# Attention logits in sets of eight array tiles

### What is the reference?

```python
q = rope((layernorm(x) @ Wq).reshape(32, 64, 32, 8), pos)
k, v = split(ctx @ Wkv)                       # k is turned by rope too
w = softmax(einsum('bqhd,bkhd->bhqk', q, k) / sqrt(8))
x = x + einsum('bhqk,bkhd->bqhd', w, v).reshape(32, 64, 256) @ Wout + bout
z = layernorm(x) * gamma + beta
logits = einsum('bnd,des->bnes', l2norm(z) * scale, l2norm(mu))
slot_in = einsum('bnd,bnes->besd', z, softmax(logits, over=e))
h = gelu(slot_in @ W1 + b1)                   # 16 experts of 128 slots
x = x + einsum('bsd,bns->bnd', h @ W2 + b2, softmax(logits, over=es))
```

### Which lines change?

The two calls for groups 0 and 1 and the two for groups 2 and 3 become two calls, one for each half, of all four groups. The matmuls stay the same; their order goes sequence by sequence over four groups instead of two. The wait for the k1 copies, which stood before the second half, stands before the first. All four banks are now filled at the end of the second call, and that call stands ahead of the third P transposes and of the QK projection.

```diff
-            def logits(t, g0, half):
-                if half:
-                    pe.wait_ge(k1_ready, t * 4 + 4)
-                else:
+            def logits(t, half):
+                if half == 0:
                     pe.wait_ge(q_ready, t + 1)
                     pe.wait_ge(k0_ready, t + 1)
+                    pe.wait_ge(k1_ready, t * 4 + 4)
                 for b in range(2):
-                    for g in (g0, g0 + 1):
+                    for g in range(GROUPS):
                         rows, cols = slice(32 * g, 32 * g + 32), slice(64 * b, 64 * b + 64)
                         m = mm(bank[g][cols, 256 * half:256 * half + 256].rearrange("p (j n) -> p j n", j=4),
                                qT[rows, half, cols], kT[rows, half, :, cols], start=True, stop=True)
...
                 if before:
                     transpose_p(s - 1, 1 - p, 0, more=after)
-                logits(s, 0, 0)
+                logits(s, 0)
                 if before:
                     transpose_p(s - 1, 1 - p, 1, more=after)
-                logits(s, 0, 1)
+                logits(s, 1)
                 if before:
                     transpose_p(s - 1, 1 - p, 2)
                 if after and before:
                     project_qk(s + 1)
-                logits(s, 2, 0)
                 if norms is not None:
                     mu_sums(s, norms)
                 if before:
                     transpose_p(s - 1, 1 - p, 3)
-                logits(s, 2, 1)
```

### What does the profiler show before the change?

How to read it: one execution, slowest core, us unless ns; L and a number is a source line. 1 busy time by engine, 2 the same in 40 slices (tenths; PEclk the granted TensorE clock), 3 DMA queues, 4 the chain that set the end, 5 groups by cost and what they waited for, 6 DMA issues and landing times.

```text
span 554.6 us, 14914 instructions
## 1 busy us (share of the span) xinstructions
PE 489.6 (88%) x5784; PEld 391.6 (71%) x5784; DVE 390.4 (70%) x861; ACT 305.0 (55%) x599; POOL 148.1 (27%) x248
## 2 busy tenths in 40 slices
PE   0676999998597969897999999999999999999995
PEld 0544766664465656565888888888888888888885
DVE  5787888994979897967566565756585657565653
ACT  1354556565354545651845685568555765576554
POOL 3429311234828290230131122112211121112100
PEclk9967999998789887998899999999999999999998
DMA  6500000004100100000000000000000000000000
GB/s 181 208 6 6 7 7 6 8 3 105 62 6 5 46 19 0 2 3 1 1 11 11 2 12 9 9 0 9 9 9 0 9 9 9 9 0 9 11 11 11
DMA packets 15731, 11.71 MB, mean 21 GB/s; under 512 B 7072, under 2 KB 15184, under 8 KB 15440
## 3 DMA queue, kind: packets, MB, share of 16 engines
q1 hardware_dynamic: 15696, 11.21, 6.7%
HBM read 9.11 MB, written 2.10 MB: 20 GB/s over the span
## 4 chain that ended last, share of the span: by engine, by line
PE 71%; DVE 18%; ACT 5%; issue 2%; DMA 1%; SPq 1%; POOL 0%; DVEq 0%; ACTq 0%
PE psum L944 14%; PE psum L945 12%; PE psum L946 12%; PE psum L1167 8%; PE psum L1182 6%; PE psum L994 4%; PE psum L1009 4%; DVE qkr L681 4%; PE psum L1023 4%; DVE rc L711 3%; PE psum L1043 2%; DVE mx L694 2%; DVE pb L699 2%; DVE pb L859 2%; ACT vb L494 2%
## 5 line engine op out<-in xcount | busy, mean ns | idle before, releaser
L562 ACT COPY mu_raw<-psum 128x384 f32<-128x384 f32 x96 | 41.1, 444 | 116.5 <-PE psum L1167 116.4
L837 DVE TENSOR_REDUCE es<-eb 128x4 f32<-128x512 f32 x64 | 42.8, 686 | 61.4 <-ACT eb L554 61.3
L477 ACT ACTIVATE pb<-pb 128x512 f32<-128x512 f32 x64 | 39.4, 632 | 67.8 <-DVE pb L699 67.8
L1167 PE MATMUL psum<-w_raw,eb 64*128 64x129 f32 x1024 | 68.5, 284 | 2.9 <-DVE w_raw L830 1.7
L1167 PEld LDWEIGHTS psum<-w_raw,eb 64*128 64x128 f32 x1024 | 62.4, 192 | 8.4 <-DVE pb L859 4.2
L347 POOL TENSOR_TENSOR sm<-sm,mhalf 128x1 f32<-128x1 f32 x16 | 8.8, 549 | 170.0 <-DVE sm L816 170.0
L1009 PEld LDWEIGHTS psum<-ident,pb 128*128 128x128 f32 x256 | 32.1, 159 | 29.8 <-issue 24.8
L1009 PE MATMUL psum<-ident,pb 128*128 128x128 f32 x256 | 47.4, 316 | 6.1 <-ACT vb L494 3.9
L944 PE MATMUL psum<-mun_h,xlT_l 128*128 128x512 f32 x128 | 52.2, 408 | 0.2 <-DVE xlT_l L823 0.2
L694 DVE TENSOR_REDUCE mx<-psum 128x8 f32<-128x512 f32 x64 | 41.0, 682 | 15.1 <-PE psum L994 15.1
L859 DVE TENSOR_TENSOR pb<-psum,rh 128x384 f32<-128x384 f32 x96 | 49.2, 513 | 3.3
(11 more groups left out here) (160 smaller groups left out, 1121.9 us busy)
## 6 DMA issues: line engine op xcount, KB each, us to landing
mu_raw<-in_L_ffn_mu SPq DMA_DIRECT2D x1, 2048.0 KB, 13.6
out<-w_raw SPq DMA_DIRECT2D x16, 128.0 KB, 1.7
xa<-in_x SPq DMA_DIRECT2D x1, 1536.0 KB, 9.4
ctile<-in_ctx SPq DMA_DIRECT2D x16, 64.0 KB, 1.8
w_raw<-in_L_ffn_W SPq DMA_DIRECT2D x2, 512.0 KB, 5.1
w_raw<-in_L_ffn_W SPq DMA_DIRECT2D x1, 1024.0 KB, 9.1
xa<-in_x SPq DMA_DIRECT2D x1, 512.0 KB, 3.6
mu_raw<-in_L_ffn_b SPq DMA_DIRECT2D x1, 512.0 KB, 3.0
```

The lines of the kernel that those rows point to most:

```text
L837: v.reduce_sum(es[:, 4 * c:4 * c + 4], eb[:, 4 * c:4 * c + 4, :], AX.X).then_inc(es_ready, 1)
L1167: m = mm(bank[HB[i % 3] + b][:, n * XC:(n + 1) * XC], eb[rows, e, :], xw[rows, e, :], start=True, stop=True)
```

### What were the times without the change?

| | us |
|---|---|
| median of three executions | 551.78 (546.32 to 552.67) |
| profiled execution | 556.49, span 554.6 |
| PE busy | 489.6 (88%) |
| DVE busy | 390.4 (70%) |
| ACT busy | 305.0 (55%) |
| L994 logits matmuls, busy | 46.6 |
| PE busy, 80 to 130 us | 45.23 of 50, granted clock 0.97 |
| DVE busy, 80 to 130 us | 43.47 of 50 |
| PE busy, 130 to 238 us | 89.19 of 108, granted clock 0.87 |
| DVE busy, 130 to 238 us | 91.75 of 108 |

### What was predicted before the run?

DVE was taken to pace the attention steps, with a loop around it nearly as long. Eleven steps at 0.25 us and four at 0.5 made 4.75, less about 1 in the last: 555.5 us, 8 times in 10 between 548 and 564.

### Did it help?

New time over old: 1.0105, so slower.

The changed kernel took 557.43 us (median of 23 runs, 553.92 to 561.84), the kernel before 552.55 (median of 23 runs, 546.32 to 557.19). Ratio 1.0105, 95% interval 1.0078 to 1.0131: 1% slower, about 5.8 us. A ratio leaves out executions more than 1.5% above the fastest of their kernel, so it can differ from the quotient of two medians.

A forecast was written before the change was run, and what follows sets the result against it.

The forecast's parts named there:

- A set of eight takes 0.62 us: Logits on PE: eight tiles run at once, about 0.62 us at full clock against 0.59 for four; PE saves 1.1 us a step.
- The first maximum starts 0.4 us late: DVE's first maximum in a full-clock attention step: begins near 117.2 instead of 116.77, as the first set awaits the k1 copies.
- 0.15 us of PE's saving counts: Before the V projection, which waits for P copies: only 0.15 us of PE's saving counts, so a step grows by 0.25 us.
- Eleven full-clock steps alike: Attention steps at full clock: eleven steps each grow by 0.25 us, with DVE setting the pace.
- The lower-clock steps grow by 0.5 us each: Four lower-clock steps: maximum 0.9 us later, part returned by two sets gone behind the QK projection; 0.5 us each.
- The last step costs 1 us less, its k1 copies being long done: Last attention step: k1 copies long done before the logits, so about 1 us comes off the summed 4.75 us.
- The clock held fixed: Attention steps: the sum counted eleven steps at 0.25 us and four at 0.5, with no term for a changed clock.
- The other side: DVE's 0.66 us gap absorbs its late start, six lower-clock steps keep 2 us each: 540 us; over 2% faster, chance 0.1.

### Why was the prediction right, and where it was not?

**The main cause.** The changed kernel took 557.43 us against 552.55 (ratio 1.0105) because the first logits set of each step waits up to 1.20 us for ACT's k1 copies, 14.2 us in all in its trace. Put ahead of the first set of the old kernel, this wait alone made it 2.9% slower (ratio 1.029); with six of the eight tiles of the first set issued without it, the changed kernel fell to 0.9954 of the time before. It costs in two ways. The loop grows: a plain step at full clock, one without the norms of mu, went from 11.38 to 11.90 us (the latter read with the same wait and four useless transposes in it, which left the other steps at full clock unchanged at 11.9 us). And PE stands idle ahead of dense work, after which it was granted the lower clock more often: with those four transposes in the wait the time fell to 0.9971 of that before, at a mean granted clock of 0.960, where the changed kernel had 0.942 and the kernel before, on the same chip as those four transposes, 0.947.

**The direction and the size.** The forecast was 3.75 us slower, 555.5 us, 548 to 564; measured were about 5.8 us by the ratio. Right in sign and range, somewhat short, and in part by luck: the wait was rightly named, but most terms of the sum came out otherwise, as follows.

**A set of eight takes 0.62 us: right.** 78.01 to 78.63 at full clock and 1.10 us at the lower, where a set of four took 0.59 and 1.06. The Trainium skill ("TensorEngine Tiling (Array Packing)", Key Properties) has tiles work independently of each other; the trace agrees, up to eight of 32 rows by 64 columns.

**The first maximum starts 0.4 us late: nearly right.** From the end of the k1 copies to the first maximum it was 1.58 us before (115.19 to 116.77), 2.0 in the forecast and 2.09 in the trace, with 0.43 us of DVE idle in front of it. That is 0.5 us later.

**0.15 us of PE's saving counts: wrong.** It was to come back before the V projection, since PE had been 0.15 us behind the P copies there. But now PE waits for these copies, and passing a wait took 0.15 us itself (84.07 to 84.22). From the first maximum to the next k1 copies' end it is 9.81 us, where it was 9.80. So a plain step grew by 0.5 us, not by 0.25.

**Eleven full-clock steps alike: wrong.** The four steps with the norms of mu were paced by PE, at 12.13 to 12.16 us from query copy to query copy. In three of them the sets of eight took this down to 11.90 or 11.91; the fourth took 12.35. Together that is a gain of 0.5 us that the forecast did not have. Of the later steps at full clock one grew by 0.22 us (14.02 to 14.24) and one not at all (12.54).

**The lower-clock steps grow by 0.5 us each: wrong.** The forecast moved their first maximum by 0.9 us and gave part back for the two sets that are gone. In the trace the four such steps did not grow: two fell by 0.6 and 0.7 us (14.22 to 13.58, 14.46 to 13.75), two stayed within 0.1. PE was busy for 1.9 us less in each of the two that fell. How long such a step takes hangs on how much of it is at the lower clock: in the second trace of the kernel before, the one of 14.46 us took 11.75.

**The last step costs 1 us less, its k1 copies being long done: wrong.** In the trace before they ran from 233.65 to 234.80, and the first set started under them at 234.06. The changed kernel waits 0.82 us there, the clock falls at 233.5, and the step takes 11.57 us instead of 9.77.

**The clock held fixed: wrong, and the largest miss.** The forecast left the lower clock where it had stood. In the trace it fell behind the new wait at 114 us, in a step that had been at full clock, and the step took 13.68 us instead of 11.46. With the last step these are 4.0 us. Against that, the kernel before has a fall at 126 us that is gone after, and the step with it took 22.46 us instead of 24.16, so within this one trace the stage as a whole is no longer than before (209.66 us; 210.92 and 208.64 before).

**How the loss divides.** This stays open; the executions give bounds only. The changed kernel's mean granted clock was 0.942, that of the kernel before 0.947 to 0.952 in the three groups of executions for which it is on record. In the kernel before, executions at 0.962 took 546.3 to 547.1 us and those at 0.942 took 556.5 to 557.6, some 0.5 us for each 0.001; in the changed kernel it was about 0.3. A loss of 0.005 to 0.010 is by that 1.5 to 5 us, an estimate. At the same 0.942 the changed kernel took 557.3 to 558.1 us, under 1 us more than the kernel before: there nearly all of the loss goes with the clock. But with the four useless transposes it took 550.9 to 553.0 us at 0.960 to 0.963, some 5 us more than the kernel before at 0.962: with a high clock the longer loop shows, though the added transposes may have a part in it. Where the clock falls changes from execution to execution.

**The other side.** The faster outcome supposed that DVE's gap would absorb the delay. The gap (DVE waiting for ACT's xT copy) shrank by about 0.1 us only, from 0.65 us to 0.52 to 0.56 in the steps with the norms of mu, and was 1.04 us in the plain step at 112 us: it hangs on the same loop through the V copies and moved with it.

### What carries over to other kernels?

Merging instructions into fuller sets also merges their waits: look at which operand comes last, and what engine time was hidden behind the half that did not need it. If one part must wait, issue the part that need not (here six of eight tiles) ahead of the wait. And price an idle stretch of TensorE by more than its length: what follows may run at the lower clock, so a wait ahead of dense work can cost more than the loop shows.

### What did the runs show of the hardware that was not expected?

- Stretches of the lower clock began behind waits of only 1.2 us, and at full clock up to there: 3.3 us at 0.50 behind one in the changed kernel, and one in each of five steps in a row when the old kernel was given the same wait. The changed kernel's trace has eight waits of 1.17 to 1.20 us, and only the one at 114 us has a fall behind it; another fall stands behind a wait of 0.82 us. So the wait makes a fall likelier, not certain.
- Four extra transposes a step, whose result is thrown away, made a kernel 1.3% faster; eight made it 0.8% faster only, with holds of PE of 0.59 and 1.16 us in the attend matmuls that nothing in the profile explains.
- The end of ACT's last copy and the start of the set that waits for it were 0.14 us apart in every step that was read (77.87 to 78.01, 114.03 to 114.17, 233.07 to 233.21).
